# Causal heads: quad loop written out, value pieces and output turn of a quad spread over four heads

**Trace summary.** How to read it: one execution, slowest core, us unless ns; L and a number is a source line. 1 busy time by engine, 2 the same in 40 slices (tenths; PEclk the granted TensorE clock), 3 DMA queues, 4 the chain that set the end, 5 groups by cost and what they waited for, 6 DMA issues and landing times. The chain is left out here.

```text
span 2811.8 us, 67770 instructions
## 1 busy us (share of the span) xinstructions
PE 2507.7 (89%) x21568; PEld 1553.1 (55%) x21568; DVE 2118.3 (75%) x5845; ACT 1788.9 (64%) x4219; POOL 1352.6 (48%) x1491
## 2 busy tenths in 40 slices
PE   5699999999898999999998966699999999699997
PEld 2366666666564666666665633345555555355443
DVE  7677777787575878777775666688888888288997
ACT  7777777777344777777774445446666666556665
POOL 6666565655223565666651244323333333345565
PEclk8799999999999999999999986789999999899999
DMA  4111111111001111111110003412222221000000
GB/s 118 29 27 30 27 30 27 30 27 27 17 0 25 27 30 30 27 30 27 30 27 18 0 11 96 122 54 67 65 64 62 68 67 53 2 8 12 12 16 16
DMA packets 66226, 102.40 MB, mean 36 GB/s; under 512 B 16404, under 2 KB 42576, under 8 KB 61392
## 3 DMA queue, kind: packets, MB, share of 16 engines
q1 hardware_dynamic: 65088, 100.73, 13.8%
q10 hardware_dynamic: 1040, 0.52, 0.1%
HBM read 49.58 MB, written 16.78 MB: 24 GB/s over the span
## 5 line engine op out<-in xcount | busy, mean ns | idle before, releaser
L547 POOL TENSOR_TENSOR rot_a<-rot_a,rot_b 128x512 f32<-128x512 f32 x256 | 326.5, 1275 | 453.5 <-DVE rot_b L735 453.5
L1450 DVE TENSOR_REDUCE maxima<-scores_a 128x1 f32<-128x512 f32 (+3 forms) x1024 | 429.9, 482 | 75.2 <-PE scores_a L1350 70.7
L1430 ACT ACTIVATE probs_t<-scores_b 128x1024 f32<-128x1024 f32 x256 | 261.6, 1022 | 228.7 <-PE scores_b L1397 228.7
L1332 POOL TENSOR_SCALAR_AFFINE_SELECT probs_t<-probs_t 128x384 f32<-128x384 f32 (+1 forms) x512 | 196.8, 409 | 398.6 <-ACT probs_t L1432 398.6
L551 POOL TENSOR_TENSOR rnorm<-sumsq,mhalf 128x16 f32<-128x16 f32 x128 | 372.8, 2913 | 14.9
L709 ACT ACTIVATE probs<-scores_ps,score_neg_max 128x128 f32<-128x128 f32 x1024 | 278.8, 384 | 79.6 <-DVE score_neg_max L754 79.6
L570 PE MATMUL qk_ps<-wq,ht 128*128 128x512 f32 x512 | 259.9, 631 | 10.8 <-issue 5.8
L754 DVE TENSOR_REDUCE score_neg_max<-scores_ps 128x8 f32<-128x1024 f32 x128 | 156.8, 1225 | 134.6 <-PE scores_ps L627 134.6
L1348 PE MATMUL scores_a<-k_stack,q_stack 96*128 96x512 bf16 (+3 forms) x1024 | 243.4, 309 | 10.1 <-PEq L1034 6.6
L584 PE MATMUL ring<-ident,qk_normed 128*128 128x128 f32 x1024 | 158.2, 278 | 48.1 <-ACT v L671 43.4
L1397 PE MATMUL scores_b<-q_stack,k_stack 128*128 128x512 bf16 (+3 forms) x1024 | 184.0, 302 | 16.2 <-ACT probs_t L1430 12.5
(11 more groups left out here) (199 smaller groups left out, 6126.0 us busy)
## 6 DMA issues: line engine op xcount, KB each, us to landing
vx<-v SPq DMA_DIRECT2D x256, 130.0 KB, 2.3
q_stack<-qk_split SPq DMA_DIRECT2D x96, 192.0 KB
k_stack<-qk_split SPq DMA_DIRECT2D x96, 192.0 KB
qk_split<-qk_parts SPq DMA_DIRECT2D x16, 768.0 KB, 3.7
out_dram<-out SPq DMA_DIRECT2D x16, 256.0 KB, 2.3
wq<-in_L_ffn_wqkv SPq DMA_DIRECT2D x3, 768.0 KB, 4.6
q_stack<-neg_max_parts SPq DMA_DIRECT2D x96, 8.0 KB, 2.3
w_routed<-in_L_ffn_Wr SPq DMA_DIRECT2D x1, 1024.0 KB, 5.3
```

The lines of the kernel that those rows point to most:

```text
L547: pool.tensor_tensor(A1[:, io], A1[:, io], A2[:, io], ALU.add).then_inc(q["radd"].sem, 1)
L1332: pool.affine_select(diag, diag, [[0, n_], [1, P]], ALU.is_ge, 0.0, base=0, channel_multiplier=-1).then_inc(cut.sem, 1)
L1430: act.activation(PT[u][c][:, 0:1024], B[:, 0:1024], ACT.Exp).then_inc(ex.sem, 1)
L1450: last = dve.tensor_reduce(MX[g][:, hh % GH, i:i + 1], A[:, OFF[i]:OFF[i] + (i + 1) * P], AX, ALU.max)
```

**Timings so far.**

| what | value |
|---|---|
| time, median of 3 | 2815.87 us (2812.4 to 2817.53) |
| the profiled execution | 2813.6 us, span 2811.8 us |
| granted TensorE clock, mean | 0.955 of full speed |
| busy: PE, DVE, ACT, POOL | 89%, 75%, 64%, 48% of the span |
| causal heads, 1900 to 2400 us of the span, in slices of 100 us | PE 96.8 to 98.2 us, DVE 80.9 to 82.8, ACT 61.2 to 62.2, POOL 35.9 to 36.5, clock 1.00 |

**Reference program.**

```python
q, k, v = jnp.split(x @ w_attn + b_attn, 3, axis=2)      # each to (batch, 16 heads, 512, 8)
attn = jnp.einsum('bhqd,bhkd->bhqk', q, k) * scale
probs = jax.nn.softmax(jnp.where(mask, attn, -jnp.inf), axis=-1)   # mask: lower triangle
out = jnp.einsum('bhqk,bhkd->bhqd', probs, v)
```

**Modification.** The loop over pairs of batches becomes code for every batch, so indices are constants, and the semaphore marks (`settle`) that the loop used go. A quad's pieces 2 and 3 move from the fourth head of the next quad to the first head of the one after it; pieces 0 and 1 stay at its second and third head. The turn, with its store, moves from the second to the fourth head. The maxima are transposed one head later (heads 4 and 12, counted from 0), and VectorE's part of that also one head later.

```diff
-        PIECES = [[], [0], [1], [2, 3]]
+        PIECES = [[2, 3], [0], [1], []]
...
-            def run(eng, first, second, last=None, late=3):
+            def run(eng, first, second, last=None, late=4):
...
-                heads(0, 0, True, False)
-                heads(1, 1, True, True)
-                with eng.Fori(1, NB // 2) as bp:
-                    for ub in range(2):
-                        heads(bp * 2 + ub, ub, True, True)
-                heads(NB, 0, False, True)
+                for b in range(NB + 1):
+                    heads(b, b % 2, b < NB, b > 0)
...
                     def second(b, ub, hh):
...
-                        if at_least(n, 1) and PIECES[c]:
-                            values(n - 1, (hh // QH - 1) % 2, PIECES[c])
-                        if c == 1 and at_least(n, 2):
-
-                            went = (b + 1) * 2 - 2 + (hh > 3) + (hh > GH + 3 and not (isinstance(b, int) and b == NB - 1))
-                            pe.wait_ge(nm.sem, nm.at(went, 1))
-                            turn(n - 2)
+                        if c == 0 and n >= 2:
+                            values(n - 2, n % 2, PIECES[c])
+                        elif 0 < c < QH - 1 and n >= 1:
+                            values(n - 1, 1 - n % 2, PIECES[c])
+                        elif c == QH - 1 and n >= 2:
+                            turn(n - 2, {GH - 1: b * 2 + 1, H2 - 1: b * 2 + 2 if b + 1 < NB else None}.get(hh))
...
                     run(pe, first, second, last)
+                    values(NQ - 2, 0, [2, 3])
                     values(NQ - 1, 1, [0, 1, 2, 3])
...
                     def second(b, ub, hh):
                         n, c = b * (H2 // QH) + hh // QH, hh % QH
-                        if c == 1 and at_least(n, 2):
+                        if c == QH - 1 and n >= 2:
                             store(n - 2, quad(b, hh, 2))
...
-                    run(dve, first, second, last, 4)
+                    run(dve, first, second, last, 5)
```

More of the change, by code:

```diff
@@ L1247, in quad @@
                 b, c = back(b, hh // QH, k, H2 // QH)
-                return S[:, bass.ds(b * TB, TB), QH * D2 * c:QH * D2 * (c + 1)].rearrange("p i (h d) -> p i h d", d=D2)
-            def run(eng, first, second, last=None, late=3):
+                return S[:, b * TB:(b + 1) * TB, QH * D2 * c:QH * D2 * (c + 1)].rearrange("p i (h d) -> p i h d", d=D2)
+            def run(eng, first, second, last=None, late=4):
                 def heads(b, ub, do1, do2):
@@ L1264, in heads @@
                             last(b, ub, 0)
-                heads(0, 0, True, False)
-                heads(1, 1, True, True)
-                with eng.Fori(1, NB // 2) as bp:
-                    for ub in range(2):
-                        heads(bp * 2 + ub, ub, True, True)
-                heads(NB, 0, False, True)
-            def at_least(n, low):
-                return not isinstance(n, int) or n >= low
+                for b in range(NB + 1):
+                    heads(b, b % 2, b < NB, b > 0)
             with nc.Block() as block:
@@ L1281, in maxima @@
                         sp.wait_ge(mp.sem, mp.at(b * 2 + g))
-                        settle(sp, ready)
                         for c in range(3):
@@ L1294, in _ @@
                     maxima(0, 0, 0)
[L1295 to L1304, removed]
+                    for b in range(1, NB):
+                        for g in range(2):
+                            maxima(b - 1 + g, (b - 1 + g) % 2, 1 - g)
+                            if b + 1 < NB:
+                                load(b + 1, (b + 1) % 2, g)
+                    maxima(NB - 1, (NB - 1) % 2, 1)
                 @block.gpsimd
@@ L1320, in second @@
                             n = b * (H2 // QH) + hh // QH
-                            if at_least(n, 2):
+                            if n >= 2:
                                 pool.wait_ge(pv.sem, pv.at(n - 2))
-                                settle(pool, ready)
                             pool.tensor_copy(VS[(hh // QH) % 2][:, :, :, 0:D2], quad(b, hh))\
@@ L1343, in first @@
                         for s, tiles in enumerate(([3], [1], [0, 2])):
-                            if at_least(m, 1):
+                            if m >= 1:
                                 pe.wait_ge(red.sem, red.at(m - 1, s + 1))
@@ L1358, in values @@
                             pe.wait_ge(vs.sem, vs.at(n))
-                            if at_least(n, 1):
+                            if n >= 1:
                                 pe.wait_ge(os_.sem, os_.at(n - 1))
@@ L1367, in values, with turn @@
                                 last.then_inc(pv.sem, 1)
-                    def turn(n):
+                    def turn(n, maxima=None):
                         pe.wait_ge(os_.sem, os_.at(n))
-                        if at_least(n, 1):
+                        if maxima is not None:
+                            pe.wait_ge(nm.sem, nm.at(maxima, 1))
+                        elif n >= 1:
                             pe.wait_ge(st.sem, st.at(n - 1))
@@ L1403, in last @@
                         pe.wait_ge(red.sem, red.at(b * H2 + g * GH + GH - 1))
-                        if at_least(n, 1):
+                        if n >= 1:
                             pe.wait_ge(nm.sem, nm.at(n - 1, 1))
                         done = b * (H2 // QH) - 4 + (2 * g + 2) - 2
-                        if at_least(done, 0):
+                        if done >= 0:
                             pe.wait_ge(st.sem, st.at(done))
@@ L1426, in second @@
                         u = (hh // QH) % 2
-                        if c == 0 and at_least(n, 2):
+                        if c == 0 and n >= 2:
                             out(n - 2)
@@ L1444, in first @@
                         m, g = b * H2 + hh, hh // GH
-                        if hh % GH == 0 and at_least(b, 1):
+                        if hh % GH == 0 and b >= 1:
                             dve.wait_ge(mt.sem, mt.at(b * 2 + g - 2))
@@ L1470, in last @@
                         dve.wait_ge(nm.sem, nm.at(n, 1))
-                        if at_least(b, 1):
+                        if b >= 1:
                             dve.wait_ge(mdma[g].sem, (b - 1) * 48 + 48)
```

**Predicted.** TensorE was taken as the limit in the causal heads; 0.38 us gained less 0.1 us per quad, net 0.28 us over some 60 quads, is 17 us, loop's end and tail about cancelling: 2798 us, range 2784 to 2814 us.

**After the run.** Change in run time: -1.2%.

The changed kernel takes 2779.84 us (median; 2777.27 to 2780.99) against 2814.47 us for the kernel before on the same chip: ratio 0.9875, 95% interval 0.9858 to 0.9892, or 35 us less (30 to 40).

A forecast was written before the change was run, and what follows sets the result against it.

The forecast's parts named there:

- the loop's end: Between passes of the loop over pairs of batches: passed seven times, writing it out gains about 1 us in all.
- the longer tail: At the tail of the written-out kernel: costs about as much as the loop's end gives, about 1 us.
- the gap at the first head: First head of each quad, no value piece: TensorE waits some 0.38 us until ScalarE empties `scores_b`; the change removes it.
- every head gets work: Causal heads: pieces 2 and 3 at the first, turn at the fourth cover the exponential, removing 0.38 us per quad.
- It adds perhaps 0.1 us per quad: Fourth head: cost of the turn standing alone among bf16 scores and the store lying after that head's maxima.
- TensorE's wait for ScalarE: First head of each quad: some 0.38 us until ScalarE has emptied `scores_b`, taken as what is left to gain.
- some 60 quads: Causal heads: net gain of 0.28 us per quad over some 60 quads, 17 us.
- The forecast's case for a loss: Fourth head: store delays maxima 0.82 us, TensorE waits 0.41 us per quad; about 2824 us. Slower by over 0.2%: chance 0.10.
- the forecast's count of VectorE's time: VectorE per quad: store 0.82 us and four heads of maxima 6.8 us fit into 9 us, about 1.5 us spare.

**Why the forecast had the mechanism right and its size too small.**

**The main cause of the gain: after the change each of a quad's four heads has float32 work between its two sets of scores, so TensorE no longer waits, neither for ScalarE nor for VectorE. The distances between the scores of neighbouring heads were 1.72, 2.98 (or 3.09), 2.21 and 2.22 us and became 2.22, 2.43 (or 2.54), 2.22 and 1.78 us, so that 16 heads take 34.83 instead of 36.75 us.** `scores_b` has one buffer, and from one head's scores through the exponential to the next head's it takes about 1.72 us, however little else TensorE has to do: in the last batch, which has no `scores_a`, most heads take that long too. Its own work at a head without pieces or turn takes 1.34 us (0.55 us for `scores_b`, 0.79 for `scores_a`). Such a head wastes 0.38 us; a head with the turn takes 1.78 us, and hides the exponential. This accounts for 27.4 of the 32.5 us between the two profiled executions.

**The loop gives nothing; that was right.** Written out with the old order, the kernel took 2815.88 us against 2813.59 us (ratio 1.0005, 0.9995 to 1.0015). The forecast gave the loop's end about 1 us in all, and took about as much back for the longer tail.

**The place and the size of the gap at the first head were right.** The forecast read 0.38 us from one quad; in every other quad it is 0.28 us. It also said that the gap closes because every head gets work, and the runs confirm that this needs both moves. With the pieces moved alone the kernel took 2808.39 us, and the wait of 1.72 us stood at the fourth head; with turn, store and maxima moved alone it took 2810.49 us, and the wait stood at the first. With both it takes 2779.84 us. The pieces are not special: with the pieces left where they were, the turn at the first head and the maxima out of the store's way it took 2782.45 us.

**"It adds perhaps 0.1 us per quad" is the term that failed; it should have been a gain.** The turn was expected to cost more when it stands alone among bf16 scores. It takes 0.44 us there against 0.49 us behind a value piece. Before, and then after:

```profile
2107.08 0.66 PE L1375 MATMUL o_back<-ident,o_quad 128*128 128x128 f32 x4
2107.57 0.71 PE L1397 MATMUL scores_b<-q_stack,k_stack 128*128 128x512 bf16 x4
```

```profile
2113.32 0.60 PE L1361 MATMUL o_back<-ident,o_quad 128*128 128x128 f32 x4
2113.76 0.71 PE L1382 MATMUL scores_b<-q_stack,k_stack 128*128 128x512 bf16 x4
```

The store was expected to come at a cost behind the fourth head's maxima. It holds VectorE for 0.49 us there, where it held it for 0.82 or 0.59 us in alternate quads, and TensorE does not wait for it. In place of the cost of 0.1 us stands a gain of 0.16 us per quad: 0.05 us for the turn and 0.11 us for the wait that follows.

**A second wait was overlooked.** The forecast counted only TensorE's wait for ScalarE. At the second head `scores_a` also came late, because the first head was too short for VectorE: the maxima of a head take it 1.69 us, and from the first head's `scores_a` to the second's it was 1.73 us, or 1.62 us (2112.66 to 2114.28) in every other quad, where the transposed maxima stand in front of the first head. The timeline of the kernel before has the wait there:

```profile
2112.66 0.38 PE L1348 MATMUL scores_a<-k_stack,q_stack 96*128 96x512 bf16 x1
2113.14 1.69 DVE L1450 TENSOR_REDUCE maxima<-scores_a 128x1 f32<-128x512 f32 x4 [0.65 <-PE scores_a L1350]
2114.28 0.38 PE L1348 MATMUL scores_a<-k_stack,q_stack 96*128 96x512 bf16 x1
2114.88 0.10 PEld L1348 LDWEIGHTS scores_a<-k_stack,q_stack 96*128 96x128 bf16 x1 [0.22 <-DVE maxima L1450]
2115.33 1.06 PE L1363 MATMUL o_t_quad<-probs_t,values_quad 128*32 128x512 f32 x8
```

From the start of these `scores_a` to the value piece behind them it took 1.05 us (2114.28 to 2115.33) and in the other quads 0.93 us (2105.15 to 2106.08), where a head without the delay takes 0.88 us (2108.11 to 2108.99). That is 0.17 and 0.05 us, and the change removes both: from one head's `scores_a` to the next it is now 1.77 us or more. Which share the new place of the maxima has in this is not shown, as no run moves them alone from the order of before.

Two quads add up: 0.38 + 0.28 us at the first heads (in the second of them the transposed maxima used 0.10 us of the gap), 0.05 + 0.17 us at the second heads, and twice 0.05 us for the cheaper turn make 0.98 us; measured is 18.38 - 17.41 = 0.97 us (17.41 is half of a batch after). The forecast had 0.28 us per quad, and it is 0.485 us: over the 56 quads of the middle batches 27 us instead of 16 us.

**The first and the last batch gain more than the others.** The forecast took some 60 quads as alike. The last batch, in which only the second set of scores is left, fell from 29.61 us to 27.32 us: there the way to the second head took 2.60 or 2.70 us, because the value piece waits until GpSimd has cleared the tiles of the head before and the turn came on top, and takes 2.02 or 2.11 us without the turn. The kernel before, in its last batch:

```profile
2415.53 1.06 PE L1363 MATMUL o_t_quad<-probs_t,values_quad 128*32 128x512 f32 x8 [0.41 <-POOL probs_t L1332]
2416.53 0.66 PE L1375 MATMUL o_back<-ident,o_quad 128*128 128x128 f32 x4
```

The first batch fell by 2.6 us, but not all of this is the order. Between 1850 and 1855 us the granted clock was 0.67 before, a mixture of its levels of 1.2 and 2.4 GHz, and 1.00 after, the upper one. With the old order written out the first `scores_b` came at 1842.46 us and the clock was 1.00 from 1845 us on (before: 1848.12 and 1855 us), and this batch took 34.93 us instead of 35.95 us. About 1 us of the gain may thus be the moment at which the clock rose; it wasn't taken apart. Together the two batches give 4.9 of the 32.5 us.

**The forecast's case for a loss did not come.** It had the store, behind the shortest head, delay TensorE by 0.41 us per quad. Such a delay exists: with the turn and store at the first head, one head after VectorE's part of the maxima, TensorE waited for the maxima and the kernel took 2795.99 us; with the maxima one head earlier it took 2782.45 us. In the change the store (fourth head) and that part (second head of every other quad) are two heads apart. That part takes VectorE 1.0 us in every other quad (2114.74 to 2115.76 before); the forecast's count of VectorE's time, which left about 1.5 us to spare in a quad, did not have it.

**What to carry to other kernels.**

Where a buffer's round trip through another engine is longer than the bare work of one step, spread the filler so that no step is without; moving it from one bare step to the next only moves the wait, and half of such a change can measure as next to nothing. Compute, for each step of the period, the larger of its own work and the round trip, and sum these over the period before and after: each rearrangement can be costed so from one timeline. Here a bare head's work is 1.34 us; pieces add 0.88 us (the 512-column one 1.09 us), the turn 0.44 us, or 0.49 us behind a piece. So a quad comes to 1.72 + 2.92 + 2.22 + 2.22 = 9.08 us before, to 9.08 us again with the pieces alone moved, or with turn, store and maxima alone moved, and to 2.22 + 2.43 + 2.22 + 1.78 = 8.65 us with both; measured are 9.19, 9.16, 9.19 and 8.71 us. Then do the same for the second engine (here VectorE's store and maxima), and keep its extra pieces of work apart.

**What the runs showed that was not expected.**

TensorE's busy time hides its idle time almost completely. In the same 400 us, before and then after (busy us of each engine with instructions; then granted clock, DMA share and GB/s):

```profile
1900.00:2300.00 400.00, 392.70 (x3683) 207.85 (x3682) 330.67 (x871) 246.59 (x416) 144.80 (x393) 1.00 0.24 66
```

```profile
1900.00:2300.00 400.00, 391.91 (x3824) 219.64 (x3878) 344.58 (x921) 265.04 (x438) 152.63 (x414) 1.00 0.26 71
```

TensorE's matmuls are busy for 392.70 and 391.91 us, 98% in both, though the kernel after does 36.75 / 34.83 = 1.055 times the heads in that time. The other engines' busy time does rise with the work (VectorE by 4%, ScalarE by 7%), and so does the weight load's, by 219.64 / 207.85 = 1.057. By the busy share alone at most 2% could have been gained in this stretch; 5% was.

The Trainium skill says in "Perfetto Trace Analysis", Identifying the Most-Contended Engine, that the busy time of matmuls is not a good measure of how close TensorE is to its limit, and that the share of peak arithmetic reached and the busy time of the weight loads are to be used instead. This trace agrees in that the weight loads' busy time followed the work done, 1.057 against 1.055, and that of the matmuls did not. The same page, under Optimization Strategy, takes a gap that repeats regularly on the engine that should be full as a possible sign that buffers have run out. That is what the 0.38 us were, the wait for the one `scores_b`; here the gap went without another buffer.
